# First cross attention: values' products of a group one head later on TensorE, output copy one head later on VectorE

**Profiler page.** The page is one execution under the profiler, slowest core; times in us unless marked ns, Lnnn a source line. Parts: engine busy times, 40 slices in busy tenths (PEclk is TensorE's granted clock), DMA queues, the critical chain, the costliest instruction groups (busy, mean ns, idle before and its releaser), DMA issues. The chain is left out here.

```text
span 1704.0 us, 25209 instructions
## 1 busy us (share of the span) xinstructions
PE 1337.6 (78%) x7544; PEld 694.5 (41%) x7547; DVE 1387.7 (81%) x2394; ACT 1311.6 (77%) x2978; POOL 1075.3 (63%) x714
## 2 busy tenths in 40 slices
PE   6777898996677776867776877767756899899989
PEld 4554555553322222332222332222322466566543
DVE  4655788896529999999999999999998588778835
ACT  4444787884658999999999999999975788777730
POOL 2001566661048999999999999999996254444410
PEclk9999899997978889999989988999977999999979
DMA  3000000001045434455434545443440511121000
GB/s 105 2 1 2 1 2 2 1 2 26 7 174 208 178 122 173 164 210 199 165 132 165 200 167 199 174 146 147 185 150 25 185 51 51 51 99 50 1 1 25
DMA packets 70229, 168.19 MB, mean 99 GB/s; under 512 B 20420, under 2 KB 40152, under 8 KB 56664
## 3 DMA queue, kind: packets, MB, share of 16 engines
q1 hardware_dynamic: 68680, 166.17, 27.1%
q10 hardware_dynamic: 1168, 0.53, 0.1%
q0 software_dynamic: 256, 0.01, 0.0%
HBM read 131.04 MB, written 35.65 MB: 98 GB/s over the span
## 5 line engine op out<-in xcount | busy, mean ns | idle before, releaser
L1785 POOL TENSOR_TENSOR ma_hs<-ma_dtuR,ma_Bt 128x1024 f32<-128x1024 f32 x192 | 449.4, 2369 | 12.3 <-DMA ma_dtuR<-ma_dtu_d 6.9
L914 POOL TENSOR_TENSOR x_pr<-x_pr,x_rec 128x512 f32<-128x512 f32 x256 | 267.9, 1047 | 244.2 <-DVE x_rec L1203 244.2
L1162 ACT ACTIVATE x_pr<-x_sm,x_mx 128x256 f32<-128x256 f32 x512 | 255.4, 500 | 62.6 <-DVE x_mx L1194 58.8
L1868 PE MATMUL ps<-ma_hs,ma_fold 128*32 128x512 f32 x1024 | 157.7, 744 | 180.4 <-DVE ma_hs L2204 172.3
L2016 ACT ACTIVATE ps<-ma_dtR,ma_A 128x512 f32<-128x512 f32 x384 | 248.7, 680 | 48.6 <-DVE ma_hs L2204 41.4
L1793 POOL TENSOR_TENSOR ma_hs<-ma_hs,ma_Ct 128x1024 f32<-128x1024 f32 x112 | 264.2, 2370 | 22.3 <-DVE ma_hs L2198 21.9
L2198 DVE TENSOR_TENSOR_SCAN ps<-ps,ma_hs 128x1024 f32<-128x1024 f32 x112 | 255.9, 2285 | 7.9 <-ACT ps L2016 7.9
L2046 ACT ACTIVATE ma_rowB<-ma_dtuT,ma_BT 128x128 f32<-128x128 f32 x512 | 232.8, 525 | 1.3
L2198 DVE TENSOR_TENSOR_SCAN ma_hs<-ps,ma_hs 128x1024 f32<-128x1024 f32 x80 | 180.7, 2275 | 5.3 <-ACT ps L2016 5.3
L2204 DVE TENSOR_TENSOR ma_hs<-ps,ma_Ct 128x1024 f32<-128x1024 f32 x144 | 176.3, 1224 | 5.0
L990 PE MATMUL ps<-ident,x_pr 128*128 128x128 f32 x1024 | 154.2, 283 | 17.1 <-ACT x_pT L1076 12.7
(11 more groups left out here) (325 smaller groups left out, 2594.7 us busy)
## 6 DMA issues: line engine op xcount, KB each, us to landing
ma_dtuR<-ma_dtu_d SPq DMA_DIRECT2D x32, 1024.0 KB, 6.8
ma_dtR<-ma_dt_d SPq DMA_DIRECT2D x32, 1024.0 KB, 6.6
ma_Bt<-ma_bc_d SPq DMA_DIRECT2D x16, 1024.0 KB, 5.0
ma_Ct<-ma_bc_d SPq DMA_DIRECT2D x16, 1024.0 KB, 7.4
ma_dtu_d<-ma_dtu SPq DMA_DIRECT2D x32, 256.0 KB, 2.0
ma_dt_d<-ma_dt SPq DMA_DIRECT2D x32, 256.0 KB, 2.3
keys_d<-ma_kv SPq DMA_DIRECT2D x32, 256.0 KB, 2.6
values_d<-ma_kv SPq DMA_DIRECT2D x32, 256.0 KB, 2.0
```

What stands on the lines that cost most here:

```text
L914: pool.tensor_tensor(pr[:, r, :, :], pr[:, r, :, :], rec[:, r, :].unsqueeze(2).broadcast_to([P, 2, L]), ALU.mult).then_inc(pr_done, 1)
L1162: a = act.activation(pr[:, n % RP, t, :], sm[:, n % 2, t, :], ACT.Exp, bias=mx[:, n % 2, t:t + 1], scale=-1.0, accum_out=den[:, n % RP, t: ...
L1785: pool.tensor_tensor(hs[:, k % SLOTS, :, :], dtuR[:, h, q, :].unsqueeze(1).broadcast_to([P, 2, CH]), rows(Bt, k), ALU.mult).then_inc(dbu_d ...
L1868: mm = pe.matmul(c.ps[q * E32:(q + 1) * E32, Y[h], :], fold[:, :], hs[:, (k0 + q) % SLOTS, a, :], start=False, stop=(j % 2 == 1 and a == 1 ...
```

**Old kernel.**

- time, median of 3 (lowest to highest): 1708.91 us (1708.18 to 1709.97)
- profiled execution, its own time: 1705.7 us
- profiled execution, span: 1704.0 us
- TensorE busy: 1337.6 us (78%)
- VectorE busy: 1387.7 us (81%)
- ScalarE busy: 1311.6 us (77%)
- GpSimd busy: 1075.3 us (63%)

**Reference program.**

```python
def _L0_xattn_ref(query, key_value, mask, Wq, bq, Wk, bk, Wv, bv, Wo, bo):
    E, H, D = 128, 16, 8
    Q = (query @ Wq.T + bq).reshape(B, Lq, H, D)
    K = (key_value @ Wk.T + bk).reshape(B, Lkv, H, D)
    V = (key_value @ Wv.T + bv).reshape(B, Lkv, H, D)
    scores = jnp.einsum('bqhd,bkhd->bhqk', Q, K) / jnp.sqrt(jnp.float32(D))
    scores = jnp.where(mask[:, None, None, :] == 0, -jnp.inf, scores)
    probs = jax.nn.softmax(scores, axis=-1)
    context = jnp.einsum('bhqk,bkhd->bqhd', probs, V).reshape(B, Lq, E)
    return context @ Wo.T + bo
...
x = x + _L0_attn_ref(_layernorm(x), ...)
x = x + _L0_xattn_ref(_layernorm(x), ctx_1024, mask_BxS2_ik0, ...)
x = x + _L0_ffn_ref(_layernorm(x), ...)
x = x + _L1_attn_ref(_layernorm(x), ...)
x = x + _L1_xattn_ref(ctx_1024, _layernorm(x), mask_BxSxS2_fk1, ...)
x = x + _L1_ffn_ref(_layernorm(x), ...)
```

**Modification.** With `small`, `weigh` for a group is issued one step later on TensorE, behind the next head's transposes, and one more closing step is run. `output_bank` also moves one step later on VectorE, behind the next head's maxima, reciprocal and copy, again with one more closing step. The second cross attention keeps its order. All instructions are the same ones. The last group of a batch is now multiplied in step 5 of the next batch and its output copied in step 6.

```diff
@@ -1042,7 +1042,7 @@
                     for i in (n,) if small else (n, n + 1) if n % 2 == 0 else ():
                         for a, b_, p_, f in late(i, LAG, b, p, first):
                             turn(b_, a, f)
-                    for g, b_, p_, f in groups(n, b, p, first):
+                    for g, b_, p_, f in groups(n - 1 if small else n, b, p, first):
                         weigh(b_, p_, g, f)
 
                 def body(b, p, fresh, first, last):
@@ -1059,7 +1059,7 @@
                             out_projection(b, fresh, False)
                         step(b, p, n, first)
                 looped(pe, body)
-                for n in range(NH, NH + LAG + 1):
+                for n in range(NH, NH + LAG + (2 if small else 1)):
                     step(B - 1, 1, n, False)
                 out_projection(B, False, True)
 
@@ -1235,7 +1235,7 @@
                         for a, b_, p_, f in late(n, LAG, b, p, first):
                             evacuate_turned(dve, b_, a, f)
 
-                    for g, b_, p_, f in groups(n - 1, b, p, first):
+                    for g, b_, p_, f in groups(n - 2 if small else n - 1, b, p, first):
                         if (g + 1) % (NG // NO) == 0:
                             output_bank(b_, (g + 1) // (NG // NO) - 1, f)
 
@@ -1256,7 +1256,7 @@
                         if n == LAG + 4 and not first:
                             finish(b)
                 looped(dve, body)
-                for n in range(NH, NH + LAG + 2):
+                for n in range(NH, NH + LAG + (3 if small else 2)):
                     step(B - 1, 1, n, False)
                 finish(B)
```

**Outcome.** Change in run time: +1.0%.

The kernel with the change takes 1727.17 us (median; 1721.86 to 1731.18) against 1709.44 us; the ratio is 1.0102, with an interval of 1.007 to 1.0134. It is slower by some 17.7 us. The direction is that of the forecast, the size is twice it and lies above its range.

A forecast was written before the change was run, and what follows sets the result against it. It took TensorE and VectorE, coupled in a ring in the first cross attention, as the bound. Per batch +2.0 us (+1.4 in the seventh) less 0.8 gives +1.2; over 6 to 7 batches 8 us: 1717 us, range 1708 to 1725.

The forecast's parts named there:

- TensorE and VectorE are coupled, and a wait that TensorE takes on is paid: First cross attention: the two engines form a ring, TensorE busy 143.4 of 158.0 us, so nearly every TensorE wait is paid.
- Each of four groups a batch gives back 0.2 us, 0.8 us in sum: Transposes ahead of the values' products: eight joined are busy 1.09 us, twice four 1.32; about 0.2 us saved per group.
- The output projection stands 1.4 us: At the batch's turn: the output copy, one head later, ends near 237.5, so TensorE waits 1.4 us before the output projection.
- The query projection starts 1.0 us later, the next scores 2.0 us later: At the batch's turn: projection waits for the residual's addition, 1.0 us later; 1.0 us of products behind it delay scores 2.0.
- The strongest way to the other side: TensorE's idle 14.6 us in six batches absorbs the late projection, 32 groups save 0.2 us each: 1703 us; faster 0.12.

**Why the prediction was right in direction and wrong in size.**

The forecast was some 8 us slower: 1717 us, range 1708 to 1725. The kernel took 1727.17 us, and 1725.42 us when it was run again, 17.7 us over the kernel before both times.

**The main cause.** The change makes the kernel 17.7 us slower because it opens one wait of TensorE and lengthens another at each turn of a batch in the first cross attention, where the last batch's output is projected and the next batch's projections begin. The output copy, one head later on VectorE, comes behind a head's maxima, reciprocal and copy, and the output projection waits 1.57 to 1.65 us for it at seven turns, 11.3 us in all. The first group's products, which filled the time in which the query projection waits for the residual, now stand behind that projection: +1.00 us at six turns. Moving only the last group and the output copy took 9.5 us more; moving only the first group 5.9 us more; moving all groups but not the output copy 6.1 us more. The period of a batch went from 26.02 to 28.63 us, and the parts add up to it within 0.01 us. Some 2.5 us more, an estimate, come from two stretches in which TensorE was granted its lower clock.

**TensorE and VectorE are coupled, and a wait that TensorE takes on is paid: right.** TensorE was busy 143.4 of 158.0 us over six batches of the kernel before. With the last group and the output copy moved, each new wait of 1.65 us lengthened the batch by 1.70 us. The Trainium skill, page "Trainium Architecture — The Big Picture", section "Inside one NeuronCore", says that every engine has its own instruction stream and that they meet only through semaphores. By that rule an instruction's place in its own list decides what it waits behind, and the trace agrees: no instruction was added, and the kernel became 17.7 us slower.

**Each of four groups a batch gives back 0.2 us, 0.8 us in sum: wrong, and the largest miss.** It was worked out from busy times: eight transposes in one piece are busy 1.09 us, two pieces of four 1.32 us. But the two pieces join in one of the four groups alone, the second. In the third and the fourth the second piece needs the PSUM bank that the copy of two heads earlier frees, and that copy is the one that the products waited for: in the changed kernel it waits 0.48 and 0.51 us, apart from the first. In the first group the query projection stands between the two pieces. With the middle groups alone moved, the third group's products stood 5.84 us behind the second's where it had been 5.78, and the transposes waited 0.48 us in the products' stead; a batch gave back 0.10 us, all of it in the second group. The prediction said in one sentence that this wait would be taken over by the transposes, and in the one before booked a saving that needs the transposes not to wait. Over the stage that is about 5 us of missing gain (0.8 x 7 = 5.6 us booked, 0.6 us there).

**The output projection stands 1.4 us: right in kind, 1.65 us in size.** The output copy was thought to come 0.4 us sooner, as it is no longer ahead of that head's maxima. The maxima can't start that much sooner: in the changed kernel they wait 0.32 us for that head's scores. Over the seven waits it is 11.3 - 7 x 1.4 = 1.5 us.

**The query projection starts 1.0 us later, the next scores 2.0 us later: too small.** The 1.4 us of the first wait were thought to be regained in part before the second. Next to nothing was: from output projection to query projection it is 4.50 us after and 4.56 us before. So the two terms add in full, 1.65 + 1.0 us, where the sum had 2.0; beyond the 1.5 us just named that is 6 x 0.4 = 2.4 us.

**Not foreseen: the clock.** In the batch that holds the loop's jump back and in the one behind it, the changed kernel's TensorE drops once each to the lower of its two levels, for 3.4 us. Busy times and granted clock (last column but two) of the changed kernel ahead of the second drop, in it, and in the same place of an earlier batch:

```profile
300.00:307.00 7.00, 3.63 (x24) 2.50 (x23) 5.86 (x25) 4.06 (x14) 3.18 (x4) 1.00 0.00 1
307.00:312.00 5.00, 5.00 (x34) 2.78 (x33) 1.21 (x6) 1.45 (x5) 1.04 (x1) 0.66 0.00 0
...
268.00:275.00 7.00, 3.63 (x23) 2.50 (x24) 5.74 (x23) 4.38 (x16) 3.49 (x4) 1.00 0.00 0
```

In the 7 us ahead of the drop TensorE was busy 3.63 of 7.00 us, less than its share in a whole batch (23.66 of 28.60 us), as the two waits of 1.65 and 1.72 us lie in them; then a stretch of 3.4 us is granted 1.2 GHz and not 2.4. The two batches with a drop took 31.88 and 30.19 us. The first holds the loop's jump, which is 28.36 - 26.02 = 2.34 us in the kernel before; 31.88 - 28.63 - 2.34 = 0.9 us and 30.19 - 28.63 = 1.6 us, 2.5 us together, are the drops' price by this estimate. The Trainium skill, page "TensorE: Matmul & The Clock Gate", section "What's actually happening", says that the array's clock is gated by how busy TensorE has lately been, with 1.2 and 2.4 GHz as its states. The trace agrees in so far as both drops went to 1.2 GHz, behind stretches with less work than usual, in both profiles at the same places. Thin work alone does not settle it. The same two waits, of 1.57 to 1.72 us each, stand at five other turns of the changed kernel, three of them with the same 3.63 or 3.64 of 7.00 us busy (268 to 275 us in the last row, 239.5 to 246.5, 330.2 to 337.2), and no drop follows. Around the loop's jump the kernel before was busy 2.81 us of 5.00 (280 to 285 us) and had no drop, the changed one 2.78 us of 5.00 in the 5 us up to its drop (288.6 to 293.6 us). The kernels with the first group moved had one or two drops, those with it in place none; that its move causes them was not tested by itself, and what sets off the drops stays open.

**The sum as it should have been:** 11.3 us for the output projection, 6 x 1.0 us for the query projection, less 0.6 us for the middle groups, and 2.5 us for the clock: 19.2 us in the stage. From its first query projection to its last residual addition the stage takes 218.7 us before and 238.0 us in both profiles of the change, +19.3 us. The forecast's sum (7.8 us before rounding) and its four misses make up the 19.2 us: 5.0 us of saving that did not come, 1.5 and 2.4 us of waits, 2.5 us of clock. From the first to the last output copy the trace shows 195.3 us against 177.7, +17.6 us, which holds six of the seven waits (9.7 us): 9.7 + 6.0 - 0.6 + 2.5 = 17.6. The stages behind the cross attention moved the other way by 1 to 4 us: from the last residual addition to the end of the span it is 1310.7 us in one profile of the change, 1313.8 in the other, and 1315.1 us before. The profiles don't say more than that the same code varies so much from one execution to the next.

**The strongest way to the other side,** that TensorE's idle time absorbs the late projection, failed: the idle time was itself waits in the same ring, not a reserve. Of the 14.6 us that TensorE was idle in six batches of the kernel before, 11.3 us were waits for VectorE and 3.3 us for ScalarE.

**What to carry to other kernels.**

In a ring of in-order engines, price a moved instruction by what it lets go later, not by busy time: follow from the moved instruction to the next one on the other engine that waits for it, and see how many instructions now stand in between. A piece of work that stands ahead of a wait is free up to the length of that wait; moved behind it, it costs its full length, here 1.0 us each time. Before a saving from joining two pieces is booked, check that the second piece does not wait for the very thing that kept the first one waiting.

**What the runs showed of the hardware.**

In the kernel with the change TensorE's granted clock dropped to 1.2 GHz for 3.4 us behind the loop's jump, and again in the next batch behind two waits of 1.65 and 1.72 us, at the same places in two profiles taken apart; the drops cost 0.9 and 1.6 us beyond the waits, by subtraction, with the jump taken at its 2.34 us. The same two waits at five other turns drew no drop, three of them with the same 3.63 or 3.64 of 7.00 us busy, so that in these traces a drop cannot be foretold from the work just ahead of it alone. The batch with the jump back of the loop was 2.34 us longer than the one before it in the kernel before, 2.27 us with the middle groups moved and 2.36 us with the last group and the output copy moved; none of these had a drop in it.

In the kernel before, joined transposes save less in start times than in busy times: eight in one piece delay the next scores by 277.06 - 276.04 = 1.02 us, four by 280.76 - 280.17 = 0.59 us, so joining saves 0.16 us and not 0.23. In the changed kernel the switch from products straight to scores has a break of 0.41 us in the weight loads, as the one from products to transposes had in the kernel before; from transposes to scores it is 0.17 us.
